# An adaptive feed-forward kernel: the gate parts' transposition moves two main products down the TensorE stream, and the products after the last main product go

### What does this kernel compute?

```python
# x: (32, 128, 2048); per batch row b a 128x128 matrix mixed from 8 by a small MLP's softmax
y   = einsum('boi,bih->boh', att @ weight, x) + (att @ bias_k)[:, :, None]
xf  = y.reshape(-1, 2048)
routing   = softmax(xf @ gate_w.T)               # 8 experts
in_scale  = routing @ in_channel_scale
out_scale = routing @ out_channel_scale
ffn = (xf * in_scale) @ sign(weight).T * out_scale + bias
return x + ffn.reshape(y.shape)
```

### What does the change do?

The transposition of the gate parts is issued after main product 33 in place of 31, so that products 32 and 33 stand between the out scale products and it (30 steps; the first step keeps its place, the last has none). The 19 products after the last main product are no longer issued.

```diff
     Y_AT = 31
     FIRST_TURN_AT = 42
+    TURN_AT = 33
...
                         out_scales(b, odd)
                     if not more:
                         continue
-                    if m == (FIRST_TURN_AT if loading else Y_AT):
+                    if m == (FIRST_TURN_AT if loading else TURN_AT):
                         gate_turn(q)
                     if m == ROUTE_AT:
                         route_transpose(q)
...
             steps(pe, step)
 
-            flat = signs[:, 0, 0, :]
-            for lanes, times in ((16, 10), (32, 9)):
-                line = flat.rearrange("p (a l s) -> p l a s", l=lanes, s=RUN)
-                to = ring[0][:, :].rearrange("p (l a s) -> p l a s", l=lanes, s=RUN)
-                for _ in range(times):
-                    nc.tensor.matmul(to, halves[1][:, 0, 0, :], line, start=True, stop=True)
```

### What does the profiler show before the change?

How to read it: one execution, slowest core, us unless ns; L and a number is a source line. 1 busy time by engine, 2 the same in 40 slices (tenths; PEclk the granted TensorE clock), 3 DMA queues, 4 the chain that set the end, 5 groups by cost and what they waited for, 6 DMA issues and landing times.

```text
span 1150.2 us, 19549 instructions
## 1 busy us (share of the span) xinstructions
PE 1144.9 (100%) x6995; PEld 953.0 (83%) x6995; DVE 581.6 (51%) x1433; ACT 212.2 (18%) x430; POOL 187.2 (16%) x164
## 2 busy tenths in 40 slices
PE   8999999999999999999999999999999999999999
PEld 6888888888888888888888888888888888888887
DVE  5545555445565445555454654455554546544541
ACT  5921011111111110111111111111111111111110
POOL 4311011111011110111110111101111101111010
PEclk8999999999999999999999999999999999999999
DMA  9921221111211211211112112112111121121100
GB/s 332 386 101 53 66 72 52 65 57 55 75 57 57 72 53 62 75 54 60 57 55 75 57 57 75 54 57 75 57 57 57 55 75 61 53 75 56 57 37 37
DMA packets 50966, 87.54 MB, mean 76 GB/s; under 512 B 5476, under 2 KB 9732, under 8 KB 50951
## 3 DMA queue, kind: packets, MB, share of 16 engines
q1 hardware_dynamic: 50208, 87.21, 22.1%
q10 hardware_dynamic: 742, 0.11, 0.1%
HBM read 53.72 MB, written 33.58 MB: 76 GB/s over the span
## 4 chain that ended last, share of the span: by engine, by line
PE 98%; DMA 1%; ACT 1%; POOL 0%; issue 0%; ACTq 0%; DVE 0%; POOLq 0%
PE main L610 81%; PE ring L483 8%; PE small L495 3%; PE ring L520 2%; PE spare L483 1%; PE ring L529 1%; PE small L502 1%; DMA bias_part_table<-results 1%; PE ring L640 0%; PE main L540 0%; ACT signs L343 0%; PE small L506 0%; ACT bias_rows L357 0%; ACT L395 0%; PE ring L552 0%
## 5 line engine op out<-in xcount | busy, mean ns | idle before, releaser
L610 PE MATMUL main<-signs,halves 128*128 128x512 f32 x4096 | 945.0, 388 | 0.0
L610 PEld LDWEIGHTS main<-signs,halves 128*128 128x128 f32 x4096 | 763.0, 188 | 153.4 <-issue 0.7
L308 POOL TENSOR_TENSOR xs<-xs,bias_rows 128x512 f32<-128x512 f32 x128 | 174.3, 1394 | 900.3 <-PE spare L483 892.5
L725 DVE TENSOR_TENSOR results<-main,out_scale 128x512 f32<-128x512 f32 x128 | 88.3, 689 | 287.5 <-PE main L610 224.4
L676 DVE TENSOR_TENSOR y<-ring,bias_y 128x512 f32<-128x512 f32 (+1 forms) x128 | 76.8, 622 | 218.6 <-PE ring L483 215.8
L729 DVE TENSOR_TENSOR results<-results,xs 128x512 f32<-128x512 f32 x128 | 105.8, 826 | 13.7 <-POOL xs L308 0.5
L349 ACT ACTIVATE halves<-y 128x512 fp32r<-128x512 f32 x128 | 79.8, 633 | 164.2 <-DVE y L688 164.2
L483 PEld LDWEIGHTS ring<-mixed,xs 128*128 128x128 f32 x896 | 105.0, 192 | 3.7 <-DVE mixed L660 1.4
L362 ACT ACTIVATE gate_parts<-small 128x128 f32<-128x128 f32 x32 | 8.8, 276 | 537.5 <-PE small L495 537.5
L483 PE MATMUL ring<-mixed,xs 128*128 128x128 f32 x896 | 105.7, 275 | 1.2 <-DVE mixed L660 1.2
L683 DVE TENSOR_TENSOR halves<-y,halves 128x512 fp32r<-128x512 f32 x128 | 88.0, 688 | 9.1 <-ACT halves L349 3.0
(11 more groups left out here) (87 smaller groups left out, 200.0 us busy)
## 6 DMA issues: line engine op xcount, KB each, us to landing
xs<-in_x SPq DMA_DIRECT2D x128, 256.0 KB, 3.1
out<-results SPq DMA_DIRECT2D x128, 256.0 KB, 2.5
w_loaded<-in_ffn_wT SPq DMA_DIRECT2D x16, 1024.0 KB, 8.4
bias_y<-bias_table SPq DMA_DIRECT2D x30, 64.0 KB, 3.5
out_scale<-in_scales SPq DMA_DIRECT2D x1, 512.0 KB, 4.8
mix_w<-in_mixT SPq DMA_DIRECT2D x1, 512.0 KB, 5.6
mlp_in<-in_mlp SPq DMA_DIRECT2D x1, 217.0 KB, 2.5
gate<-in_gate_w SPq DMA_DIRECT2D x1, 64.0 KB, 2.4
```

The costliest lines, as they stand in the source:

```text
L308: nc.gpsimd.tensor_tensor(xs[odd][:, columns(n)], xs[odd][:, columns(n)], bias_rows[:, columns(n)], ALU.add).then_inc(x_biased, 1)
L610: done = nc.tensor.matmul(main[n % 2][:, :].rearrange("p (l a s) -> p l a s", l=LANES, s=RUN), halves[odd][:, k, half, :], signs[:, n, k, ...
L725: nc.vector.tensor_tensor(results[n % 2][:, :], main[n % 2][:, :], out_scale[:, columns(n)], ALU.mult).then_inc(scaled, 1)
```

### How long did it take before?

| | |
|---|---|
| time, median of 3 runs | 1151.72 us (1151.59 to 1154.34) |
| profiled execution, time | 1151.97 us |
| its span | 1150.2 us |
| mean granted TensorE clock | 0.997 of full speed |
| TensorE busy (products) | 1144.9 us (100%) |
| VectorE, ScalarE, GpSimd busy | 581.6, 212.2, 187.2 us |

### Faster or slower?

Change in run time: +0.23%.

The kernel with the change takes 1154.66 us (median of 8 runs, 1153.91 to 1155.97), the kernel before 1151.91 us beside it (8 runs, 1151.39 to 1154.34): a ratio of 1.0023 with a 95% interval of 1.0013 to 1.0033. It is 2.75 us longer, 0.46 us above the top of the range.

The account below looks back on a forecast made before the run. TensorE's stream of main products was taken to bound the kernel. Nearly nothing from the steps (3 us either way) and some 0.9 us saved at the end gave 1150.8 us, range 1147.6 to 1154.2.

Parts of the forecast that it names:

- The end: At the kernel's end: without the spare products the span ends with the store of VectorE's last result, some 0.9 us sooner.
- The wait for the copy is hardly worth its length: Before the transposition: of TensorE's 0.28 us wait for ScalarE's copy, at most 0.13 us a step can go.
- The transposition is almost hidden where it stood: Behind the out scales: TensorE stands 0.24 us anyway; VectorE's read comes at 7.99 us with or without the transposition.
- Moving it changes a step by nearly nothing in the middle: In thirty loop steps: between 0.1 us won and 0.1 us lost each, 3 us either way, nearly nothing in the middle.
- The forecast of up to 0.1 us lost a step: In the loop: the slower edge of the per-step estimate, 3 us over thirty steps.
- The strongest way to slower that was named: Transposition breaks up the main stream: 0.33 us in thirty steps, 9.9 less 0.9, 1160.7 us; slower by over 0.3%: chance 0.15.

### Why was the prediction wrong?

The main cause of the longer time is the pace of the main products behind the moved transposition. In the two first traces, product 36 to product 67 of a batch row follow each other every 226 ns where they had followed every 223 ns: 7.40 us against 7.31 us for the same 32 products. That makes 0.09 us a step and 2.5 us over 29 steps. The end, 0.95 us shorter, takes a part of it back. With the transposition moved alone the kernel took 1155.92 us against 1153.64 (ratio 1.0021, 1.0012 to 1.0030), with the products at the end removed alone 1152.54 us (0.9992, 0.9983 to 1.0001).

The starts show two patterns. In one the intervals are 230, 224, 221 and 218 ns and repeat (four, 223.3 ns on average), in the other there are seven (226.7 ns). What the transposition costs by itself is read from the start of product 36, against the last step before, which has no transposition; there the four out scale products start at 1122.27 us, and product 36 is this line of TensorE's timeline:

```profile
1123.71 0.39 PE L610 MATMUL main<-signs,halves 128*128 128x512 f32 x1
```

The steps of the prediction, judged by this:

- **The wait for the copy is hardly worth its length: right.** The 0.28 us wait is gone from 30 steps, and product 36, counted from 0 in a batch row, starts no earlier for it. TensorE stands 0.24 us behind the four out scale products also where no transposition follows them.
- **The transposition is almost hidden where it stood: this reading failed.** It rested on two numbers that were equal by chance. VectorE got the block 7.99 us after the out scales both in a step with the transposition and in the last step, which has none. But product 36 starts 1.53 us after the out scales with the transposition in its old place and 1.44 us without one, in the last step. So it cost 0.09 us where it stood. What made the two numbers equal is that the products behind it then came 0.1 us sooner, in the pattern of four, while those of the last step came in the pattern of seven. A mark far down the stream, taken for the price of one instruction, held a second effect of the same size and the other sign.
- **Moving it changes a step by nearly nothing in the middle: right up to product 36, in the first pair of traces.** That product starts 1.54 us after the out scales in the new place, 0.01 to 0.02 us later than before. In two further traces of the new place it starts 1.57 to 1.58 us after them, 0.04 us later.
- **The step that failed the forecast is the term left out, the pace.** It was taken as the same before and after. With the transposition after product 33, none of the 87 steps of three traces has the quicker pace from product 36 to 67; with it after product 31, in four traces with three different ends, 68 of 116 steps have. The step is 35.16 us in one of the three traces and 35.24 in two (the first of the loop 35.20), where the first trace before had 35.07 throughout; with the transposition after product 35 all are of 35.17, and the kernel took 1154.20 us against 1153.64 (ratio 1.0007, 0.9997 to 1.0016). The forecast of up to 0.1 us lost a step covers the 0.09 us of the first pair, but as an outer edge and for another reason; it does not cover the 0.17 us of the two other traces.
- **The end: right.** Some 0.9 us were forecast, 0.95 us are in the trace, and the run with only that part is shorter by 1.1 us, with an interval that just reaches 1. Cut to 4 columns, the 19 products give the same (ratio 0.9990, 0.9981 to 1.0000).
- **A loss of 1.05 us behind the loop** was in the first trace of the change and made its account worse. A second trace of the same kernel does not have it, nor do the traces of either part alone, while a kernel with only shortened products at the end has one of 0.79 us. The record points to the loading of instructions: in these two traces the first of four 16 KB loads of instructions near the end of the kernel landed 2.07 us after the y products behind the loop started, in the six others before they started. No run was made to test that, so it is not shown, and the loss is not put down to the change.

How much the change costs depends on the kernel before, and so does the size of the miss. In the first comparison, whose trace before has all steps at 35.07 us, it is 2.75 us (1151.91 to 1154.66). A later trace of the same kernel has two thirds of its steps at 35.2 us. Against that one a second trace of the change differs by 2.4 us in the steps (1021.92 against 1019.52 us) and by 0.17 in the step behind them, but the last step and the end give 1.2 back, 0.3 of it because the last step fell into the pattern of four, and the start another 0.55. There the whole change measured 1154.86 us against 1154.04, a ratio of 1.0005 (0.9995 to 1.0015), which is no difference to speak of. The strongest way to slower that was named, 0.33 us a step for the transposition between main products, is not what happened: up to product 36 it cost 0.10 to 0.13 us.

What sets the pattern is not settled. It changes from step to step on the same instructions with nothing between the products, so neither the order of the work nor its data decides it alone. The last step shows the pattern of seven in the traces of the unchanged kernel, without VectorE's routing or GpSimd's additions beside it, and the pattern of four in the second trace of the changed one, so their load does not decide it either. That the place of the transposition picks it through the instant at which the stream resumes is argued, not shown: seen from the out scales, the first main product behind the transposition in its old place starts at 0.55 us in steps of either pattern. Nor is it traced why the moved transposition gave 35.16 in one execution and 35.24 in others. The timings were not all taken on one chip, and each run was traced in one execution, so what the other executions had in their steps is not known.

### What carries over to other kernels?

When an engine is fully booked by one stream, read the pace of the stream on both sides of an edit, by the starts of the same instructions, before a difference is put down to the instruction that was moved. A wait is worth only what remains when the engine would have stood there anyway: a place in the program without the waiting instruction shows how much that is. And before an effect of 0.2% is explained, look whether the unchanged kernel has the same spread from step to step.

### What was not expected of the hardware?

- The same 36 products of 512 columns behind the same transposition took 8.29 us in one step and 8.39 us in the next, at a granted clock of 1.000 in that execution of the unchanged kernel. The starts settle into one of two repeating patterns, 223.3 or 226.7 ns on average, and in these traces keep it until the stream is interrupted. The Trainium skill's page "TensorE: Matmul & The Clock Gate", section "Back-to-back issue gap", gives about 131 ns a product of 512 columns in a stream of weight loads and products, and about 216 ns for an isolated one. These traces have two paces, both longer than either.
- TensorE stood idle for 0.55 us and for 0.82 us just behind the loop in two of eight traces, without a wait that the profile names. They are the two in which the first of the four 16 KB loads of instructions near the end of the kernel landed 2.07 us after the y products behind the loop started; in the other six it had landed before.
